# The last two tiles' rows of the first expert group by one-hot products

**Profiler page.** One profiled execution on the slowest core, in us unless ns is written; L12 is line 12 of the kernel. 1 busy time (PEld: TensorE's weight loads), 2 busy tenths in 40 slices (PEclk: granted clock), 3 DMA queues, 4 the chain that ended last, 5 costly groups with the idle time before them and its releaser, 6 DMA issues.

```text
span 781.5 us, 12391 instructions
## 1 busy us (share of the span) xinstructions
PE 745.3 (95%) x4826; PEld 558.7 (71%) x4826; DVE 433.0 (55%) x988; ACT 304.9 (39%) x508; POOL 148.2 (19%) x159
## 2 busy tenths in 40 slices
PE   5999899999999999987999999999999999999993
PEld 3444344453645444467999999999999998888882
DVE  4123457676767655875566545555555565656521
ACT  2022112121222211331555555565556656565620
POOL 2132030404132210105101111211311220120201
PEclk9999999999999999999999999999999999999997
DMA  9999999999999999611354644746665766575402
GB/s 338 401 422 386 421 385 404 391 383 415 378 424 376 422 418 411 255 55 35 121 186 151 182 161 149 217 133 209 176 223 178 210 187 223 192 237 182 114 1 28
DMA packets 35133, 198.85 MB, mean 254 GB/s; under 512 B 4540, under 2 KB 4924, under 8 KB 14080
## 3 DMA queue, kind: packets, MB, share of 16 engines
q1 hardware_dynamic: 29680, 187.81, 63.3%
q0 software_dynamic: 4672, 9.11, 6.2%
q10 hardware_dynamic: 720, 1.10, 0.5%
HBM read 188.16 MB, written 9.85 MB: 253 GB/s over the span
## 4 chain that ended last, share of the span: by engine, by line
PE 83%; DMA 7%; DVE 4%; SPq 2%; issue 2%; ACT 1%; POOL 1%; POOLq 0%; DVEq 0%
PE ps L800 9%; PE ps L759 9%; PE ps L1000 8%; PE ps L1002 8%; PE ps L1001 8%; PE ps L1022 4%; PE ps L1024 4%; PE ps L1023 4%; PE ps L1030 4%; PE ps L1029 4%; PE ps L1031 4%; DMA arena<-in_w_out 3%; PE ps L815 3%; PE ps L832 3%; DMA arena<-in_ctx_turned 3%; PE ps L727 2%
## 5 line engine op out<-in xcount | busy, mean ns | idle before, releaser
L461 POOL TENSOR_TENSOR small<-small 128x1 f32<-128x1 f32 x64 | 20.9, 326 | 594.7 <-DVE yb_space L1543 197.3
L1002 PE MATMUL ps<-xT,low_a 128*128 128x288 f32 (+5 forms) x384 | 110.2, 287 | 0.0
L1186 ACT ACTIVATE hid<-ps 128x288 f32<-128x288 f32 (+5 forms) x128 | 50.6, 396 | 143.9 <-PE ps L1002 141.4
L1512 DVE TENSOR_TENSOR h_ring<-hid,h_ring 128x288 fp32r<-128x288 f32 (+5 forms) x128 | 55.7, 436 | 90.4 <-ACT h_ring L1191 90.4
L800 PE MATMUL ps<-arena 128*64 128x512 f32 (+1 forms) x416 | 94.5, 598 | 2.2 <-DMA arena<-in_ctx 1.3
L1392 DVE TENSOR_TENSOR low_a<-w_raw_a,high_b 128x2048 fp32r<-128x2048 f32 x32 | 73.3, 2292 | 39.5 <-ACT high_b L1126 39.5
L1079 ACT COPY arena<-ps 128x512 f32<-128x512 f32 (+2 forms) x93 | 43.9, 528 | 111.7 <-PE ps L734 59.9
L759 PE MATMUL ps<-arena 128*64 128x512 f32 x384 | 85.5, 596 | 0.8 <-DMA arena<-in_ctx_turned 0.6
L1000 PE MATMUL ps<-xT,high_b 128*128 128x288 f32 (+5 forms) x256 | 74.9, 292 | 0.0
L1001 PE MATMUL ps<-xT,high_b 128*128 128x288 f32 (+5 forms) x256 | 73.4, 287 | 0.0
L1002 PEld LDWEIGHTS ps<-xT,low_a 128*128 128x128 f32 x384 | 72.6, 189 | 0.0
(11 more groups left out here) (196 smaller groups left out, 1616.5 us busy)
## 6 DMA issues: line engine op xcount, KB each, us to landing
arena<-in_ctx_turned SPq DMA_DIRECT2D x48, 1024.0 KB, 22.8
arena<-in_ctx SPq DMA_DIRECT2D x48, 1024.0 KB, 23.5
w_raw_a<-in_w SPq DMA_DIRECT2D x48, 1024.0 KB, 4.9
w_raw_b<-in_w SPq DMA_DIRECT2D x16, 1024.0 KB, 4.9
arena<-in_mask SPq DMA_DIRECT2D x8, 800.5 KB, 26.5
arena<-in_w_qkv SPq DMA_DIRECT2D x3, 1024.0 KB, 9.5
arena<-in_ctx SPq DMA_DIRECT2D x16, 130.0 KB
out<-res SPq DMA_DIRECT2D x8, 256.0 KB, 22.1
```

The costliest lines, as they stand in the source:

```text
L1002: mm = pe.matmul(o, w_low[2 * f][:, cols], high[:, k, 0:w.width], start=False, stop=(k == KC - 1))
L1186: nc.scalar.activation(hid[:, c % 2, 0:w.width], bank(c % UP_BANKS)[:, 0:w.width], ACT.Gelu).then_inc(gelu_done, 1)
L1512: dve.tensor_tensor(h_ring[:, c % RING, 1, 0:w.width], hid[:, c % 2, 0:w.width], h_ring[:, c % RING, 0, 0:w.width].bitcast(F32), ALU.subtr ...
```

**Old kernel.**

- median of three runs: 785.11 us
- profiled execution, its own time: 783.22 us
- its span in the trace: 781.5 us
- PE busy: 745.3 us (95%)
- VectorE (DVE) busy: 433.0 us (55%)
- ScalarE (ACT) busy: 304.9 us (39%)
- GpSimd (POOL) busy: 148.2 us (19%)
- chain that ended last: PE 83%, DMA 7%, DVE 4%, SPq 2%, issue 2%
- data moved by DMA: 198.85 MB, mean 254 GB/s

**Task.**

```
# x: 16 x 64 x 512 (1024 tokens); ctx: 16 x 1601 x 512; all float32
x = x + xattn(layernorm(x), ctx, ctx, mask, gamma, beta)  # softmax(q k^T / sqrt(512)) v, then layernorm * gamma + beta
x = x + attn(layernorm(x), W_qkv, W_out)                  # within each of the 16 sequences
x = x + ffn(layernorm(x), router_w, expert_w1, expert_w2)

def ffn(x, router_w, w1, w2):                             # 8 experts, the best 2 of each token
    top_v, top_i = top_k(x @ router_w.T, 2)
    routing_w = softmax(top_v)
    for e in range(8):
        w_e = sum(where(top_i == e, routing_w, 0))
        out += gelu(x @ w1[e].T) @ w2[e].T * w_e          # 512 -> 2048 -> 512
    return out
```

**Patch.** Tiles 0 to 5 of the first window are gathered in the drain, from a slot table that has only those tiles in it; empty slots point at spare rows, and the rows of tiles 6 and 7 and the spare rows of `tokens_x` are zeros at that time. PE turns them by products with the identity into banks 0 to 3. For tiles 6 and 7 a 128 x 288 one-hot matrix is built from each token's rank for expert 0 (`hot_places`), and the products of the tile's rows with it add the tile's tokens at their places in the same banks (`hot_rows`). The window's high and low parts are taken from there, a bank at a time. Tile 6's turn, router and rank now come before tile 7's values and own weights; one weight split moves behind tile 7's norm, another into the first window. The stores of the sums of tiles 0 to 5 move from the loop to the drain. The slot table is read once more for the first window after the last scatter.

```diff
@@ order of the fills in the drain
-                    ("u", LAST - 1), ("pt", LAST - 1), ("xn", LAST), ("out", LAST - 1), ("g", LAST), ("s", LAST),
-                    ("u", LAST), ("pt", LAST), ("xr", LAST - 1), ("out", LAST), ("logit", LAST - 1),
-                    ("xr", LAST), ("rank", LAST - 1), ("logit", LAST), ("rank", LAST)):
+                    ("u", LAST - 1), ("pt", LAST - 1), ("xn", LAST), ("out", LAST - 1), ("g", LAST),
+                    ("xr", LAST - 1), ("s", LAST), ("logit", LAST - 1), ("u", LAST), ("pt", LAST),
+                    ("rank", LAST - 1), ("out", LAST), ("xr", LAST), ("logit", LAST), ("rank", LAST)):
@@ sync, in the loop over tiles
-                    if r < LAST and blk == NBLK - 2 and runs(r - 2):
-                        store_sum(r - 2)
...
-                    store_sum(r - 2)
@@ sync, in the drain
+            for t in range(LAST - 1, TILES + 1):
+                sp.dma_start(tokens_x[t * P:(t + 1) * P, :], zeros[:]).then_inc(spare_out, 16)
+            sp.dma_start(acc[TOKENS:TOKENS + P, :], zeros[:]).then_inc(acc_set, 16)
+            for t in range(LAST - 1):
+                store_sum(t)
+            sp.wait_ge(spare_out, 3 * 16)
             for t in (LAST - 1, LAST):
+                store_token(t)
                 store_sum(t)
-                store_token(t)
@@ gpsimd
-            for t in range(LAST - 2, TILES):
-                send(t)
-            places_kept(TILES)
...
+            send(LAST - 2)
+            pool.iota(place_no_i, pattern=[[1, WIDTHS[0]]], base=1, channel_multiplier=0).then_inc(places_listed, 1)
+            pool.wait_ge(sent, (LAST - 1) * 16 * TOP_K)
+            table(STATIC[0], 0, 3, early_here)
+            pool.wait_ge(pv_block, NBLK * TILES)
+            for par in range(2):
+                pool.wait_ge(x_out[par], 16 * (TILES // 2 - 1))
+            pool.wait_ge(spare_out, 3 * 16)
+            pool.wait_ge(early_here, 16)
+            gather(STATIC[0], 3)
+            for t in range(LAST - 1, TILES):
+                send(t)
+            places_kept(TILES)
...
-            fetch(STATIC[0], 0)
+            table(STATIC[0], 0, STATIC[0].ring, m_here)
@@ tensor
-                pe.matmul(o, before_me, both[par], start=True, stop=False)
-                pe.matmul(o, ones, cum[t], start=False, stop=True).then_inc(filled, 1)
+                pe.matmul(o, ones, cum[t], start=True, stop=False)
+                pe.matmul(o, before_me, both[par], start=False, stop=True).then_inc(filled, 1)
...
+            def first_rows():
+                pe.wait_ge(masked, 2 * TILES)
+                pe.wait_ge(att_read, TILES)
+                w = STATIC[0]
+                for t, (a, m) in enumerate(w.tiles):
+                    pe.wait_ge(x_here[t], w.at(PER_THIRD[t], 1) * 16)
+                    for k in range(KC):
+                        pe.matmul(bank(k)[:, a:a + m], xg[t][0:m, k * P:(k + 1) * P], ident[0:m, 0:m],
+                                  start=(t == 0), stop=False)
+            def hot_rows(t):
+                pe.wait_ge(hot_ready, t - LAST + 2)
+                for k in range(KC):
+                    mm = pe.matmul(bank(k)[:, 0:WIDTHS[0]], xr[t % 2][:, k * P:(k + 1) * P], hot[t % 2],
+                                   start=False, stop=(t == LAST))
+                    if t == LAST:
+                        mm.then_inc(x_turned, 1)
...
+            turn_second(LAST - 1)
             own_scores(LAST)
+            router(LAST - 1)
             values(LAST)
             turn_own_probs(LAST)
-            turn_second(LAST - 1)
+            ranks(LAST - 1)
             weigh(LAST)
-            router(LAST - 1)
-            keep_busy(22)
+            first_rows()
+            hot_rows(LAST - 1)
             turn_second(LAST)
-            keep_busy(12)
-            ranks(LAST - 1)
+            keep_busy(4, open_fill("logit", LAST))
             router(LAST)
-            keep_busy(18)
+            keep_busy(18, open_fill("rank", LAST))
             ranks(LAST)
+            hot_rows(LAST)
...
-            keep_busy(72)
+            keep_busy(6, bank(TURN))
...
-            for t in range(len(STATIC[0].tiles)):
-                turn_x(STATIC[0], t)
-                keep_busy(4)
@@ scalar
             copy_fill("g", LAST, gT, shown=by_chunk)
+            copy_fill("xr", LAST - 1, xrT, shown=by_chunk)
             own_exps(LAST)
+            gate_exp(LAST - 1)
             copy_fill("u", LAST, uu)
-            copy_fill("xr", LAST - 1, xrT, shown=by_chunk)
+            act.wait_ge(filled, filled_at("logit", LAST - 1))
             copy_fill("xr", LAST, xrT, shown=by_chunk)
-            gate_exp(LAST - 1)
             gate_exp(LAST)
...
-            for t in range(len(STATIC[0].tiles)):
-                high_x(STATIC[0], t)
+            for k in range(KC):
+                act.wait_ge(x_turned, k + 1)
+                act.copy(xT_parts[0][0][:, k, 0:WIDTHS[0]], bank(k)[:, 0:WIDTHS[0]]).then_inc(x_high_ready, 1)
+            for par in range(2):
+                act.wait_ge(x_out[par], 16 * (TILES // 2))
@@ vector
+            def hot_places(t):
+                par = t % 2
+                dve.wait_ge(filled, filled_at("rank", t))
+                own.then_next(dve.scalar_tensor_tensor(out=hot_place, in0=bank(bank_at("rank", t))[:, 0:1], scalar=1.0,
+                                                       in1=both[par][:, 0:1], op0=ALU.add, op1=ALU.mult))
+                dve.tensor_scalar(hot[par], place_no, hot_place, None, ALU.is_equal).then_inc(hot_ready, 1)
...
             second_norm(LAST - 1)
+            dve.wait_ge(places_listed, 1)
+            own.then_next(dve.tensor_copy(place_no, place_no_i))
             tops(LAST)
+            route_first(LAST - 1)
+            copy_pt(LAST)
+            gates(LAST - 1)
+            hot_places(LAST - 1)
+            route_second(LAST - 1)
+            second_norm(LAST)
             split_low(STATIC[0], 2)
-            copy_pt(LAST)
-            second_norm(LAST)
-            route_first(LAST - 1)
-            gates(LAST - 1)
-            route_second(LAST - 1)
             route_first(LAST)
+            hot_places(LAST)
+            route_second(LAST)
             gates(LAST)
-            route_second(LAST)
+            for k in range(KC):
+                dve.wait_ge(x_high_ready, k + 1)
+                dve.tensor_tensor(xT_parts[0][1][:, k, 0:WIDTHS[0]], bank(k)[:, 0:WIDTHS[0]],
+                                  xT_parts[0][0][:, k, 0:WIDTHS[0]].bitcast(F32), ALU.subtract).then_inc(x_ready, 1)
...
-            split_low(STATIC[0], 3)
-            for t in range(len(STATIC[0].tiles)):
-                low_x(STATIC[0], t)
             for w in STATIC:
...
                 for c in range(FC):
                     low_h(w, c)
+                    if w.kind == 0 and c == 1:
+                        split_low(w, 3)
```

More of the change, by code:

```diff
@@ L170 @@
 PER_TILE = [len(tiles_in(width)) for width in KINDS]
+PER_X = [KC] + PER_TILE[1:]
 PER_THIRD = [[int(len(tiles_in(width)) > t) for width in KINDS] for t in range(3)]
@@ L214 @@
 STATIC_ADDS = [(sum(PER_TILE[:EXPERTS]) + 1 - half) // 2 for half in range(2)]
-def turn_bank(w, t):
-    return TURN if w.kind or t == 0 else UP_BANKS + t - 1
 def y_bank(w, t):
@@ L325, in build @@
         rest = [view(42632 + i * 2 * D, 2, D) for i in range(RESTS)]
+        hot = [arena[:, 42632 + i * WIDTHS[0]:42632 + (i + 1) * WIDTHS[0]] for i in range(2)]
+        place_no = arena[:, 45000:45000 + WIDTHS[0]]
+        place_no_i = arena[:, 45000 + WIDTHS[0]:45000 + 2 * WIDTHS[0]].bitcast(I32)
         yb = [yb_space[:, i * D:(i + 1) * D] for i in range(2)]
@@ L373, in build @@
         used = rt(1).bitcast(I32)
+        hot_place = rt(1)
         more_e, more_at = rt(MORE).bitcast(I32), rt(MORE).bitcast(I32)
@@ L403, in build @@
         row_counted = sem("row_counted")
-        zero_set, zero_out = sem("zero_set"), sem("zero_out")
+        zero_set, zero_out, spare_out = sem("zero_set"), sem("zero_out"), sem("spare_out")
         biased = sem("biased")
@@ L421, in build @@
         m_here = sem("m_here")
+        places_listed, early_here, hot_ready = sem("places_listed"), sem("early_here"), sem("hot_ready")
         x_here = [sem(f"x_here{t}") for t in range(3)]
@@ L526, in _ @@
             sp.dma_start(slots_m.rearrange("(p s) d -> p s d", p=P), nobody).then_inc(zero_out, 16)
-            sp.dma_start(tokens_x[TOKENS:TOKENS + P, :], zeros[:]).then_inc(zero_out, 16)
-            sp.dma_start(acc[TOKENS:TOKENS + P, :], zeros[:]).then_inc(acc_set, 16)
             load_turned(1, 1)
@@ L635, in _ @@
             bounds(1)
-            pool.wait_ge(zero_out, 32)
+            pool.wait_ge(zero_out, 16)
             for r in range(1, TILES):
@@ L642, in _, with table, gather @@
                     send(r - 3)
-            for t in range(LAST - 2, TILES):
-                send(t)
-            places_kept(TILES)
             rows = Steps(pool, row_steps)
-            def fetch(w, row):
```

(38 more changed lines are left out.)

**Effect.** The edit saved 1.6% of the run time.

| | before | after |
|---|---|---|
| median | 785.18 us (781.6 to 786.71, 4 runs) | 772.12 us (770.72 to 773.11, 4 runs) |
| profiled execution, its own time | 783.22 us | 773.11 us |
| its span in the trace | 781.5 us | 771.5 us |

The ratio is 0.9842, with a 95% interval from 0.9811 to 0.9874: 13.1 us less by the medians, 10.1 us less by the two profiled executions.

A forecast was written before the change was run, and what follows sets the result against it. Before the first expert group, TensorE was taken to wait on a serial chain through scatter, table read and gather. The sum 785.1 - 10.7 - 0.5 = 773.9 us led to a forecast of 773.8, 8 in 10 between 769.5 and 778.5.

The forecast's parts named there:

- Tile 7's norm some 2.5 us later: In the drain, routing tile 6 ahead of tile 7 was to put tile 7's norm some 2.5 us later.
- its picks only 0.5 us later: Tile 7's routing no longer queues behind tile 6's, so its picks were to end near 355.2 instead of 354.7 us.
- 0.8 for the rank: After tile 7's picks, its rank was to take 0.8 us on the way to the first up product.
- 0.8 for two VectorE steps: After tile 7's rank, two small VectorE steps were to take 0.8 us.
- 2.1 for four products: Four products of 288 columns for tile 7, 0.52 us each at full precision, were to take 2.1 us.
- 1.9 for the rest: Route steps and four subtractions of 0.46 us, partly hidden, were to add 1.9 us before the up products.
- 360.8 us: Forecast start of the first expert group's up products, instead of 371.5 us: 10.7 us saved.
- 0.5 us from the stores moved out of the loop: Moving 1.6 MB of stores from the loop to the drain was counted as 0.5 us saved, at most 4 us.
- The weight split and the counting: VectorE gets 2.3 us of weight split and 2.4 us of counting in the first group, where it has slack.
- The rival: Drain stores and weight loads hold the early gather until 360 us, delaying PE 12 us: 787 us; slower overall given 0.03.
- the forecast sum of 773.9: Whole kernel: 785.1 us less 10.7 for the shorter chain and 0.5 for the moved stores.

**Why the prediction was right, with two terms of its sum off.**

The main cause is what was forecast. Before the change, the first expert group waited for a scatter (2.10 us), a table read (2.22 us) and a gather (3.40 us), with the GpSimd steps between them and the turns behind them; that chain took 16.8 us from the last tile's picks at 354.7 us to the first up product at 371.52. After the change the same stretch takes 6.0 us, from 355.65 to 361.67. With the order of the steps and the stores changed alone, and the fetch left in the chain, the kernel took 782.28 us beside 783.06 before (ratio 0.9982 [0.9962, 1.0001]); with the one-hot rows and the stores left in the loop it took 771.1 us (ratio 0.9843). So the gain comes from taking the fetch out of the chain, by the early gather and the one-hot rows; neither the new order nor the moved stores gives it by itself.

Point by point:

- *Tile 7's norm some 2.5 us later, its picks only 0.5 us later.* The norm ended at 350.1 instead of 347.8 us, the picks at 355.65 instead of 354.70. The loop itself ended 0.4 us later in the trace after; counted from its end, the norm came 1.9 us later and the picks 0.5. The routing of tile 6, done earlier, no longer stood in front of tile 7's. Right, though PE's products with the gathered rows, which end 0.6 us behind the norm, now hold tile 7's turn.
- *From the picks to the first up product: 0.8 for the rank, 0.8 for two VectorE steps, 2.1 for four products, 1.9 for the rest, 360.8 us.* Measured: 0.7, 0.6, 3.53 and 1.2, and the group started at 361.67 us. The sum came out 0.9 us short, 0.45 of it from the later picks; two of its terms missed in opposite directions, by 1.4 and 0.7 us, and that they half cancel is luck. The four products were sized from a product at full clock, and the granted clock fell from 1.00 to 0.50 (2.4 to 1.2 GHz) within them, after PE had stood still for 0.75 and 0.66 us around the rank. With 12 more filler transposes in those pauses the clock stayed at 1.00, the products took 2.21 us, and the group started 3.3 us after the first of them instead of 4.6. The rest came out shorter, 1.2 us here and 1.1 with those fillers: in both kernels only the last bank's copy (0.4 us) and subtraction (0.5 us) were still to do after the last product.
- *0.5 us from the stores moved out of the loop.* None was seen, though the spread of the runs would hide so little: with the stores put back, the loop's last sums ended at 323.59 us instead of 323.50, and the kernel took 771.1 us beside 772.12. The loop moved 398 GB/s before the change, yet PE had waited only some 2 us in all for context data there, so little of those bytes can have been on the path.
- *The weight split and the counting, moved into the first group, have room there.* From the first up product to the end took 409.8 us after, 410.0 before. Right.
- *The rival: stores and loads in the drain hold the early gather back, PE loses 12 us, and the time is 787 us.* Added to the forecast sum of 773.9, 12 us make 785.9. It did not happen: the third gather was issued at 336.65 us, and PE went from tile 7's weighing straight into the gathered rows at 345.6.

The median came 1.7 us below the forecast of 773.8 us, inside its range. The traces show 10.0 us of the difference between the medians, which is 13.1 us; the profiled executions differ by 10.1. Two things on record bear on the other 3 us. The forecast starts from 785.1 us, the median of three runs, but fifteen later runs of the kernel before have a median of 783.06 us, 10.9 us above 772.12. And the traces of the changed kernel and of the one with the stores put back have a fall of the granted clock inside the loop, to a mean of 0.58 and 0.59 from 310 to 314 us: twenty products on context data, from 309 us on, took 6.21 us in both and 4.51 us, at 1.00, in the other three traces. Without these 1.7 us the two traces would differ by 11.7 us, an estimate. What remains was not settled; the loop ended between 320.8 and 323.6 us over the five traces.

The Trainium skill, page "TensorE: Matmul & The Clock Gate", Part 1, describes two states of the clock gate, half rate for an idle PE and full rate for a busy one, set by how busy PE has been. The traces agree on the two levels: 0.50 and 1.00 (1.2 and 2.4 GHz) around the four products, with a mean between them only where the change falls inside a stretch.

**What to carry to other kernels.**

Where a stage starts with a scatter to HBM, a table read and a gather, ask which rows really depend on the last producer: fetch the others early, with empty slots pointing at zeros, and add the late ones with a one-hot product straight from SBUF. Price such a step by the chain from the last pick to the first product, not by bytes: here three small transfers, with the steps between them, were worth some 10 us, and 1.6 MB of moved stores nothing that could be measured. When such a rewrite replaces long fillers by short real products, look at the granted clock of the last ones, and fill the pauses ahead of them.

**What was not expected of the hardware.**

PE had been busy for 3.8 of 4.1 us when it paused for 0.75 and 0.66 us, 0.6 us apart. The granted clock then fell from 1.00 to 0.50, and the next 3.5 us of work, about 2.2 us at the full level, paid 1.3 us for it. With filler transposes in the pauses the granted clock stayed at 1.00 in every window read there.

A pause alone does not tell what follows. Near the end of the loop PE paused for 0.26 to 0.27 us and, 3 us later, for 0.77 to 0.78 us in all five traces. The granted clock then fell to a mean of 0.58 or 0.59 from 310 to 314 us in two of them and stayed at 1.00 in the other three. What made the difference is open.
